# Reordering the opening of the first token group in a fused linear-attention and channel-mix layer

## What was changed

- The ramp-up tile is filled with 1.0 by VectorE instead of being a rounded copy of the first token tile by ScalarE. There are 12 products instead of 7 before the first transpose, and 2 instead of 1 between the first two transposes. TensorE waits for the identity after the ramp-up.
- GpSimd starts its first weight low part only when tiles 0 and 1 are normalised, then makes two, and goes on with the third when all four tiles are normalised.
- The low by high passes of jobs 0 and 1 are done by halves: the first half of the tokens before the high by high pass of job 2, the second half at the old place.
- The low parts of the weights of jobs 8 and 9 are made by VectorE instead of GpSimd.
- The load of the small vectors is issued before that of the fourth weight block; the two small operations on them come before the normalisation of tile 3; ScalarE rounds the fourth weight block after the copies of tiles 0 and 1.

```diff
--- before.py
+++ after.py
@@ -15,7 +15,7 @@
 DENOM_EPS = 1e-3
 BANKS = 8
 RING = BANKS - 1
-RAMP = 7
+RAMP = 12
 SBUF_ALIGN = 32
 G = 512
 CB = 4
@@ -40,7 +40,7 @@
 
 W_BATCHES = [(0, 1), (1, 2), (2, 3), (3, 4), (4, 8), (8, 12), (12, 16), (16, 22), (22, 28)]
 
-W_LO_POOL = [0, 1, 2, 3, 4, 5, 8, 9, 10, 11, 12, 13, 14, 15, 16, 17, 19, 21, 23, 25, 27]
+W_LO_POOL = [0, 1, 2, 3, 4, 5, 10, 11, 12, 13, 14, 15, 16, 17, 19, 21, 23, 25, 27]
 W_LO_DVE = [n for n in range(NJ) if n not in W_LO_POOL]
 
 VEC_Q, VEC_K, VEC_V, VEC_MU_R, VEC_MU_K, VEC_PROJ = range(6)
@@ -228,8 +228,8 @@
             load_tile(0, 2)
             load_weights(2)
             load_tile(0, 3)
+            sp.dma_start(vecs[:], vectors).then_inc(vec_loaded, 16)
             load_weights(3)
-            sp.dma_start(vecs[:], vectors).then_inc(vec_loaded, 16)
             for b in range(4, len(W_BATCHES)):
                 load_weights(b)
 
@@ -340,15 +340,16 @@
             pool.wait_ge(consts_ready, 1)
             tile_inverse(0)
             tile_inverse(1)
+            pool.wait_ge(tile_norm, 2)
             w_low(0)
+            w_low(1)
             tile_inverse(2)
             tile_inverse(3)
-            for n in range(1, 6):
+            pool.wait_ge(tile_norm, TILES)
+            for n in range(2, 6):
                 w_low(n)
             for c in range(CB):
                 xk_low(0, c)
-            w_low(8)
-            w_low(9)
             times_q(0, 0)
             w_low(10)
             w_low(11)
@@ -535,16 +536,14 @@
                 act.wait_ge(mm["r"], CB * g + e + 1)
                 act.activation(ex_of("r", e), bank(g, "r", e), ACT.Tanh, scale=0.5).then_inc(tanh_done, 1)
 
-            act.wait_ge(tok_loaded[0], 16)
-            round_hi(ka_hi[:, 0], res[:, 0]).then_inc(ramp_ready, 1)
             w_high(0)
             tile_high(0)
             tile_high(1)
             w_high(1)
             w_high(2)
-            w_high(3)
             tile_copy(0)
             tile_copy(1)
+            w_high(3)
             tile_high(2)
             tile_high(3)
             tile_copy(2)
@@ -692,8 +691,6 @@
 
             def tile_normalise(t):
                 dve.wait_ge(tile_rstd, t + 1)
-                if t == 0:
-                    dve.wait_ge(ramp_ready, 1)
                 dve.tensor_scalar(res[:, t], res[:, t], mean_rstd[:, t:t + 1], mean_rstd[:, TILES + t:TILES + t + 1],
                                   ALU.subtract, ALU.mult).then_inc(tile_norm, 1)
 
@@ -806,6 +803,7 @@
                 dve.wait_ge(mm["p"], CB * g + e + 1)
                 dve.scalar_tensor_tensor(res[:, e], bank(g, "p", e), vec(VEC_PROJ, e), res[:, e], ALU.add, ALU.add).then_inc(res_done, 1)
 
+            dve.memset(ka_hi[:, 0].bitcast(F32), 1.0).then_inc(ramp_ready, 1)
             dve.wait_ge(consts_ready, 1)
             def tile_moments(t):
                 tile_stats(0, t)
@@ -821,17 +819,19 @@
             tile_moments(2)
             tile_moments(3)
             tile_normalise(2)
-            tile_normalise(3)
-            tile_low(2)
             dve.wait_ge(vec_loaded, 16)
             dve.tensor_scalar(rest[:], vecs[:, VEC_MU_R * CB:(VEC_MU_K + 1) * CB], -1.0, 1.0, ALU.mult, ALU.add)
             dve.tensor_scalar(vecs[:, 0:2 * CB], vecs[:, 0:2 * CB], scale_b, None, ALU.mult).then_inc(vec_ready, 1)
+            tile_normalise(3)
+            tile_low(2)
             tile_low(3)
             dve.wait_ge(vec_ready, 1)
             for c in range(CB):
                 token_shift(0, c, xk_prev, VEC_MU_K, xk_done)
             w_low(6)
             w_low(7)
+            w_low(8)
+            w_low(9)
             k_whole(0, 0)
             running_sums(0, 0)
             q_whole(0, 0)
@@ -970,13 +970,13 @@
                 return pe.matmul(to, w_lo[:, n, c], hi[:, c], start=False, stop=(c == CB - 1))
 
 
-            pe.wait_ge(ident_ready, 1)
             def ramp(count):
                 for _ in range(count):
                     pe.matmul(psum[:, 0], ka_hi[:, 0, 0:P], ka_hi[:, 0], start=True, stop=True)
 
             pe.wait_ge(ramp_ready, 1)
             ramp(RAMP)
+            pe.wait_ge(ident_ready, 1)
 
             def transpose_tile(t):
                 pe.wait_ge(tile_norm, t + 1)
@@ -1000,14 +1000,14 @@
                 for c in range(CB):
                     first_pass(w_hi, lo, n, c, tokens)
 
-            def low_by_high(n):
+            def low_by_high(n, tokens):
                 weights_ready(n)
                 for c in range(CB):
-                    done = first_pass(w_lo, hi, n, c, slice(0, G), stop=(c == CB - 1))
-                done.then_inc(mm[JOBS[n][0]], 1)
+                    last = first_pass(w_lo, hi, n, c, tokens, stop=(c == CB - 1 and tokens != first_half))
+                return last
 
             transpose_tile(0)
-            ramp(1)
+            ramp(2)
             transpose_tile(1)
             ramp(1)
             pe.wait_ge(xs_hi_done, 2)
@@ -1016,6 +1016,8 @@
             pe.wait_ge(xs_lo_done, 2)
             high_by_low(0, first_half)
             high_by_low(1, first_half)
+            low_by_high(0, first_half)
+            low_by_high(1, first_half)
             high_by_high(2, first_half)
             high_by_low(2, first_half)
             transpose_tile(2)
@@ -1028,7 +1030,7 @@
             pe.wait_ge(xs_lo_done, 4)
             for n in range(FIRST):
                 high_by_low(n, second_half)
-                low_by_high(n)
+                low_by_high(n, second_half if n < 2 else slice(0, G)).then_inc(mm[JOBS[n][0]], 1)
 
             for g in range(GROUPS):
                 for n, (m, e) in enumerate(JOBS):
```

## The program it belongs to

```python
# 8 batches; xn = layernorm(x) over the 512 channels
qkv = xn @ Wqkv.T + bqkv                      # T 2048, C 512, 16 heads of 32
q, k = elu(q * scale) + 1, elu(k * scale) + 1
kv = k * v
k_cumsum, kv_cumsum = cumsum(k, axis=1), cumsum(kv, axis=1)
denom = clip(sum_over_head(q * k_cumsum), 1e-3)
attn = (q * kv_cumsum / denom) @ Wproj.T + bproj
x_prev = xn shifted by one token, zero first
xr = mu_r * xn + (1 - mu_r) * x_prev
xk = mu_k * xn + (1 - mu_k) * x_prev
ffn = sigmoid(xr @ W_r.T) * (square(relu(xk @ W_k.T)) @ W_v.T)
out = x + attn + ffn
```

## Baseline

| | before |
|---|---|
| time, median of 3 | 331.57 us (331.32 to 331.69) |
| span of the profiled execution, slowest core | 322.8 us (all cores 321.6 to 322.8) |
| TensorE products busy | 313.0 us, 97% |
| VectorE busy | 210.0 us, 65% |
| ScalarE busy | 162.6 us, 50% |
| GpSimd busy | 199.3 us, 62% |
| granted TensorE clock | 1.00 on all cores, 0.999 on one |

### Profiler output for the unedited kernel

How to read it: one execution, slowest core, us unless ns; L and a number is a source line. 1 busy time by engine, 2 the same in 40 slices (tenths; PEclk the granted TensorE clock), 3 DMA queues, 4 the chain that set the end, 5 groups by cost and what they waited for, 6 DMA issues and landing times.

```text
span 322.8 us, 3972 instructions; the slowest of 8 cores (321.6 to 322.8 us)
## 1 busy us (share of the span) xinstructions
PE 313.0 (97%) x1413; PEld 259.5 (80%) x1413; DVE 210.0 (65%) x308; ACT 162.6 (50%) x264; POOL 199.3 (62%) x182
## 2 busy tenths in 40 slices
PE   4799999999999999999999999999999999999996
PEld 3698888787888888888888888888888888888885
DVE  4775888999736876786424695789521586765113
ACT  3589979812824359526504437833902437842000
POOL 4459899999993188545850358745790328746410
PEclk9999999999999999999999999999999999999999
DMA  7999203240025032040025015040013100000002
GB/s 194 278 320 307 76 3 130 67 130 2 0 97 164 0 130 66 2 131 0 7 94 161 0 23 174 1 132 1 1 65 118 79 0 3 0 0 0 2 32 97
DMA packets 11475, 24.92 MB, mean 77 GB/s; under 512 B 1216, under 2 KB 1472, under 8 KB 10944
## 3 DMA queue, kind: packets, MB, share of 16 engines
q1 hardware_dynamic: 11456, 24.67, 24.1%
HBM read 20.46 MB, written 4.21 MB: 76 GB/s over the span
## 4 chain that ended last, share of the span: by engine, by line
PE 78%; DVE 9%; ACT 9%; issue 2%; DMA 1%; POOL 0%; ACTq 0%; DVEq 0%
PE psum L969 25%; PE psum L970 25%; PE psum L968 25%; ACT w_hi L435 2%; DVE w_lo L752 1%; ACT pair_hi L438 1%; PE psum L976 1%; ACT ex L513 1%; DMA res<-x_tok 1%; ACT psum L515 1%; DVE y_raw L775 1%; DVE xn L732 1%; DVE y_raw L793 1%; DVE y_raw L796 1%; ACT psum L463 1%
## 5 line engine op out<-in xcount | busy, mean ns | idle before, releaser
L968 PE MATMUL psum<-pair_hi,w_hi 128*128 128x512 f32 x304 | 118.5, 390 | 0.1
L969 PE MATMUL psum<-pair_lo,w_hi 128*128 128x512 f32 x304 | 118.4, 390 | 0.0
L970 PE MATMUL psum<-pair_hi,w_lo 128*128 128x512 f32 x304 | 118.4, 389 | 0.0
L968 PEld LDWEIGHTS psum<-pair_hi,w_hi 128*128 128x128 f32 x304 | 57.1, 188 | 12.6 <-issue 0.5
L969 PEld LDWEIGHTS psum<-pair_lo,w_hi 128*128 128x128 f32 x304 | 57.1, 188 | 11.9
L970 PEld LDWEIGHTS psum<-pair_hi,w_lo 128*128 128x128 f32 x304 | 57.1, 188 | 11.7
L513 ACT ACTIVATE ex<-psum,vecs 128x512 f32<-128x512 f32 x32 | 24.8, 774 | 51.7 <-PE psum L970 51.7
L271 POOL TENSOR_TENSOR pair_lo<-pair_raw,pair_hi 128x512 fp32r<-128x512 f32 x32 | 41.6, 1317 | 10.1 <-ACT pair_hi L438 9.8
L775 DVE TENSOR_TENSOR_SCAN y_raw<-ones,carry,psum 128x512 f32<-128x512 f32 x32 | 39.2, 1268 | 0.6
L319 POOL TENSOR_TENSOR y_raw<-y_raw,qq 128x512 f32<-128x512 f32 x16 | 20.7, 1295 | 20.6 <-DVE qq L782 19.7
L316 POOL COPY carry<-y_raw 128x2 f32<-128x2 f32 x16 | 3.5, 217 | 46.7 <-DVE y_raw L775 46.7
(11 more groups left out here) (78 smaller groups left out, 489.6 us busy)
## 6 DMA issues: line engine op xcount, KB each, us to landing
res<-x_tok SPq DMA_DIRECT2D x16, 256.0 KB, 4.6
res<-x_t SPq DMA_DIRECT2D x4, 1024.0 KB, 6.0
out_t<-res SPq DMA_DIRECT2D x15, 256.0 KB, 2.0
w_raw<-weights SPq DMA_DIRECT2D x3, 1024.0 KB, 13.7
w_raw<-weights SPq DMA_DIRECT2D x2, 1536.0 KB, 22.1
xn<-x_t SPq DMA_DIRECT2D x6, 512.0 KB, 5.5
rows<-stat_rows SPq DMA_DIRECT2D x3, 512.0 KB, 4.9
w_raw<-weights SPq DMA_DIRECT2D x4, 256.0 KB, 5.8
```

Source lines behind the costliest of these rows:

```text
L968: pe.matmul(to, w_hi[:, n, c], hi[:, c], start=(c == 0), stop=False)
L969: pe.matmul(to, w_hi[:, n, c], lo[:, c], start=False, stop=False)
L970: return pe.matmul(to, w_lo[:, n, c], hi[:, c], start=False, stop=(c == CB - 1))
```

## Forecast, written ahead of the run

TensorE was taken to set the end; 1.5 us from the front and 1.3 us from the fourth tile's wait sum to 2.8 us, hence 328.8 us. The range allows half the front gain lost to a cooler clock or late tile.

## Timing with the edit

Run time went down by 0.65%.

| | before | after |
|---|---|---|
| time, median | 331.56 us (331.32 to 331.69, 4 runs) | 329.48 us (4 runs; 329.34 to 329.49 in the three undisturbed ones) |
| ratio after to before | | 0.9935, 95% interval 0.9919 to 0.9951 |
| fifth job of TensorE starts (median of 8 cores) | 24.20 us | 21.88 us |
| first product on real data (median of 8 cores) | 10.10 us | 9.01 us |

The kernel became 2.1 us faster (1.6 to 2.7 by the interval); 2.8 us were forecast. The fifth job is the first one that is worked whole, behind the opening. The fourth execution of the changed kernel (367.07 us) had one die at a mean clock of 0.82 and is left out of the ratio.

What follows compares the result with a forecast made beforehand.

Steps and rivals of the forecast that it cites:

- The front: Opening up to TensorE's first real product: starts near 9.0 us instead of 10.51, 1.5 us won.
- The wait for tile 3: TensorE's wait for VectorE's normalisation of the fourth tile: filled by eight low products, the 1.3 us goes wholly.
- What is won in the opening is won at the end: After 16 us TensorE runs without a gap, so the opening's 2.8 us reach the end if feeding engines move too.
- The stall that was feared: Later in group 0: VectorE's added low parts delay first running sums, TensorE waits 3 us or more, 331.8 us; no chance given.

## Afterwards

### Why the forecast direction and size came true, and where 0.7 us stayed

**Main cause.** The 2.1 us come from TensorE reaching its nearly gapless part earlier: its ramp-up starts at 1.45 us instead of 4.2 to 5.0, because VectorE fills the tile for it before any token has been loaded, and the 1.3 us wait before the transposes of tile 3 is gone. The clearest pair is one chip with both kernels at full clock: 324.74 us before, 322.62 us after (ratio 0.9924, 0.9907 to 0.9942); there each core took 2.3 us less (322.4 to 320.1 on average). The kernel before with nothing but the new ramp-up took 1.0 us less per core and 0.65 us less in time (0.9980, 0.9964 to 0.9996). The other 1.3 us per core is what is left for the rest of the change. On another chip, where all kernels ran with slow-clock stretches, one part was taken out of the changed kernel at a time. The fifth job, the first that is worked whole behind the opening, then started at 22.9 us without the new ramp-up, at 22.8 without GpSimd's waits and at 22.75 without the moved low halves, against 24.3 in the kernel before and 21.9 in the changed kernel on its own chip. Each of the three is worth 0.9 to 1.0 us there. What each is worth at the end is less sure: the three kernels still ended 1.4 to 1.8 us ahead of the kernel before, 1.8 to 2.2 when set to one clock (an estimate), and the whole changed kernel was not run on that chip. The two low parts given to VectorE and the moved load of the small vectors were not tried alone.

**The front was forecast at 1.5 us and brought 1.1.** The steps held: the tile of ones was ready at 1.4 us, the twelve ramp-up products were done near 6.7, the transposes of tile 1 started at 7.4 to 7.9 us. The first real product came at 9.01 us (median of the cores; 8.9 on two other chips), as forecast. What was wrong was the starting point and its reason. The forecast took 10.51 us from one core, the last of the eight to start, while the median core of the kernel before started at 10.10 us. It laid that core's late start in part to the normalisation of tile 1, which there ran beside a GpSimd low part and took 1.49 us. That happened on four of the eight cores; on the other four the first weight block came later, the normalisation took 0.55 us, and they started no earlier (9.45 to 10.48 us against 9.90 to 10.51). What separates the cores is TensorE's pace. On three cores both groups of transposes still ran at the slow pace of the first ramp-up products (0.83 to 1.06 us for a group of four instead of 0.60 to 0.66), and from the first transpose to the first real product it took 2.8 to 3.0 us; on four, where they ran mostly at the quick pace, it took 2.1 to 2.2, whether the normalisation of tile 1 had collided or not. After the earlier and longer ramp-up the transposes of tile 1 ran at the quick pace on all eight cores (0.60 to 0.64 us), and from the first transpose to the first real product it took 2.2 to 2.4 us, but for the one core that waited for its weights. Once the ramp-up no longer holds the front, the collision does count: with the ramp-up alone one core had it and started its real products at 9.9 us, the others at 8.4 to 9.2; in the changed kernel without GpSimd's waits three cores had it and started at 9.7 to 10.2, the others at 8.7 to 9.3.

**The wait for tile 3 was forecast at 1.3 us and brought 1.6.** From the first real product to the fifth job the kernel before took 14.1 us and the changed one 12.5 us at full clock. The reason was right: low products that had to be done anyway fill the time, and the normalisation shrinks from 1.48 to 0.55 us. The size was a little small because the 1.3 us are only what the profile puts down to VectorE: from the transposes of tile 2 to the product behind those of tile 3 it was 2.33 us and is now 0.84. Either alone is not enough. With the halves put back TensorE waits 0.3 to 0.9 us for the normalisations, and with GpSimd free to start its low part the normalisation takes 1.50 us and TensorE waits 0.6 us, on one core 1.05, even behind the filled-in products. The collision is visible in the rows, VectorE's operation from one SBUF tensor to another at 0.54 us alone and 1.5 us beside a GpSimd operation. The Trainium skill, "Advanced Engine Details and Errata", "VectorE Performance Modes", says that VectorE's second SBUF port is shared with GpSimd and that GpSimd instructions and two-port VectorE instructions block each other. The rows of this case agree, in both directions: on one core GpSimd's operation began 0.12 us after VectorE's and took 1.56 us instead of 1.27.

At the fifth job the two errors, 0.4 us too much and 0.3 too little, cancel: 24.20 us became 21.4 or 21.6 at full clock, 2.6 to 2.8 us. That this sum came out is luck.

**"What is won in the opening is won at the end" lost 0.3 us, on a few cores more than one.** The step said that TensorE runs without a gap after 16 us, and that the engines which feed it move up as far as it does. There was a gap before already, 0.7 us near 60 us at full clock, where TensorE waits for a low part of the weights that VectorE makes late; it stands in both kernels and so did not spoil the sum. From the fifth job to the end of the span a core took 298.0 to 298.2 us before. After the change, at full clock on two chips, it took 298.2 to 298.6 on thirteen cores and 299.4 to 300.2 on three (the last with 1.2 us more of the wait for VectorE's low part). GpSimd moved up less. Waits of TensorE on one of those three cores, start wait and waits of the opening left out:

```profile
PE psum L968 <- DVE w_lo L749: 0.4, 1, 0.4
PE psum L968 <- issue: 0.3, 1, 0.3
PE psum L968 <- POOL pair_lo L271: 0.3, 1, 0.3
```

and what GpSimd did just before, same core:

```profile
53.47 1.02 POOL L284 TENSOR_TENSOR mean_rstd<-mean_rstd,minus_half 128x4 f32<-128x4 f32 x1
54.45 2.54 POOL L271 TENSOR_TENSOR pair_lo<-pair_raw,pair_hi 128x512 fp32r<-128x512 f32 x2
```

The first two waits are the 0.7 us of the kernel before. The third is new. It stands inside the seventeenth job, whose last low part GpSimd finishes at 56.99 us, behind a small operation of 1.02 us. In the kernel before the same low part was finished at 59.16 us on that core, so GpSimd moved up by 2.2 us where the fifth job moved by 3.5. All sixteen cores lose time at this place, 0.2 to 0.3 us on thirteen and 0.5 to 0.6 on three, though few show it as a wait.

The stall that was feared, the two low parts moved to VectorE holding up the first running sums and with them the first free banks, came in small on two of the sixteen cores. The eighth job needs the bank that the first running sum reads. VectorE and TensorE on one of the two:

```profile
22.28 4.91 DVE L749 TENSOR_TENSOR w_lo<-w_raw,w_hi 128x512 fp32r<-128x512 f32 x3 [0.20 <-ACT w_hi L436]
...
28.63 2.45 DVE L772 TENSOR_TENSOR_SCAN y_raw<-ones,carry,psum 128x512 f32<-128x512 f32 x2
```

```profile
29.96 0.50 PE L968 MATMUL psum<-pair_hi,w_hi 128*128 128x512 f32 x1 [0.21 <-DVE y_raw L772]
```

That cost these two cores 0.4 to 0.5 us. On the others VectorE was done in time.

**The slowest core gained what the average core gained.** The forecast added what happens on one core, and that was no error: with all eight cores at full clock the executions averaged 324.80 us before (18 of them) and 322.46 us after (5), 2.3 us less, and the cores 2.3 us less too. The medians, 2.1 us apart, have an interval of 1.9 to 3.0. So at full clock about 0.5 us of the 2.8 is missing, and the places above account for most of it.

**The clock was not in the sum.** The stretches at 0.81 fall on both kernels: the kernel before, run again, had 76 us of them per core on the quicker die of its chip. In one of them a product starts every 0.263 us instead of 0.228, so some 0.035 us are lost per product whichever kernel runs. The Trainium skill, "TensorE: Matmul & The Clock Gate", Part 1, describes a limiter that takes a die to 13/16 of 2.4 GHz when several of its cores run dense products, and says that it holds while the load lasts. The 0.81 of these rows agrees, but the full clock held from start to end on all eight cores in many executions on two chips, so it is not the rule for this load. On the chip with slow stretches in every execution the reordered kernels were not quite level with the kernel before: each of the three that lacked one part ran at a mean clock of 0.955 where the kernel before ran at 0.957, with a first slow stretch of 16.8 to 20.4 us against 15.3 to 15.6. By the spans of the kernel before at different clocks (about 0.25 us for each 0.001) that is up to 0.5 us given back (an estimate). The changed kernel's own first stretch, on the first chip, was 17.5 to 22.2 us long. So some of what is missing of the 2.8 us there may be clock, as the forecast's range allowed; whether the earlier start causes it is not shown. What the clock was in the executions timed at 331.57 us isn't recorded. If their spans were 1.8 us below the time, 329.8 us, they match the cores of the kernel before at a mean clock of about 0.965 on another chip (328.8 to 329.8 us), the level that the changed kernel had (0.962 to 0.969). That is an estimate; the pair at full clock doesn't need it.

### What to carry to other kernels

When TensorE runs without a gap from some point on, look for work it must do anyway and put it into the last pause before that point, and keep GpSimd off VectorE's operations on the chain that ends the pause: here each was worth about 0.9 us at the fifth job, the first behind the opening, and each alone left a wait. Size a gain on the median core as well as on the slowest, and before a late start is laid to a collision, look whether cores without the collision start earlier: here they did not. Then follow the feeding engines to the first place where one of them moved up less than TensorE. Before two spans are compared, compare their granted clocks and the difference between time and span.

### What the runs showed of the hardware that was not expected

- The same kernel took 331.6, 339.7, 344.9 and 324.7 us on four chips. Where the mean clocks of the cores were recorded, on the last three, they go with it: 0.957 and 0.935 on the two dies of the second, pairs of cores at 0.913 beside others at 1.00 on the third, 1.00 on the fourth. The change of 2 us is a tenth of that.
- Cores of one kernel and one execution can differ in clock by pairs: 322 us at 1.00 and 343 us at 0.913 in the same execution, other pairs each time.
- TensorE began at about half its later pace, a product of 512 columns every 0.45 us instead of 0.23, and became quick only later, on some cores in the ramp-up and on others during the transposes. The granted clock in the profile's tables reads 1.00 over this time too, so the pace has to be read from the distances of the products.
- An operation of VectorE and one of GpSimd that both work in SBUF held each other up, and which of them paid hung on a tenth of a microsecond between their starts. In the changed kernel without GpSimd's waits, GpSimd's low part began 0.07 us after VectorE's normalisation on one core and kept its 1.28 us, while the normalisation took 1.63. On another core it began 0.12 us after, took 1.56 us, and the normalisation kept its 0.55:

```profile
6.82 0.55 DVE L692 TENSOR_SCALAR res<-res,mean_rstd 128x512 f32<-128x512 f32 x1 [0.46 <-POOL mean_rstd L279]
```

```profile
6.94 1.56 POOL L271 TENSOR_TENSOR w_lo<-w_raw,w_hi 128x512 fp32r<-128x512 f32 x1 [0.15 <-ACT w_hi L434]
```

- In the kernel after on the first chip the stretches at 0.81 came at similar places on all cores, on the slower die near 19, 52, 126 and 204 us of the span, 15 to 19 us long: two in group 0 and one in each of the two groups behind it. Busy time by stretch on core 3, the granted clock in the third column from the end:

```profile
0.00:18.00 18.00, 15.11 (x92) 13.48 (x93) 9.22 (x23) 9.09 (x16) 9.28 (x20) 1.00 0.86 248
18.00:36.00 18.00, 18.00 (x81) 15.37 (x81) 16.96 (x18) 17.87 (x31) 13.35 (x11) 0.82 0.88 279
36.00:50.00 14.00, 14.00 (x63) 11.56 (x62) 11.65 (x22) 11.66 (x21) 13.86 (x13) 0.99 0.13 39
50.00:66.00 16.00, 16.00 (x64) 13.28 (x63) 15.20 (x20) 11.51 (x20) 15.86 (x15) 0.84 0.31 83
```

- A clock of 0.81 cost less than its ratio: products started every 0.263 us against 0.228, 15% more and not 23%. What else takes part of the 0.228 us at full clock, no run here shows.
